# A new order of tiles in the third layer of a four-layer attention and expert kernel

### What is the reference?

```python
xn = _layernorm(x, axis=-1)
x = x + _L2_attn_ref(xn, ...) + _L2_ffn_ref(xn, ...)

def _L2_attn_ref(x, w_qkv, b_qkv, w_out, b_out):
    ...
    q = apply_rope(q)
    k = apply_rope(k)
    w = jnp.einsum('bhqd,bhkd->bhqk', q, k * scale)
    w = jax.nn.softmax(w, axis=-1)
    o = jnp.einsum('bhqk,bhkd->bhqd', w, v)
    o = jnp.swapaxes(o, 1, 2).reshape(B, L, H * Dh)
    return o @ w_out + b_out

def _L2_ffn_ref(hidden_states, ...):          # 8 experts, top 2, hidden size 176
    scores = jax.nn.softmax(x @ gate_w.T, axis=-1)
    topk_w, topk_i = jax.lax.top_k(scores, K)
    topk_w = topk_w / (topk_w.sum(-1, keepdims=True) + 1e-20) * SCALE
    ...
    g = jax.nn.silu(jnp.einsum('td,edf->etf', x, w_gate)) * jnp.einsum('td,edf->etf', x, w_up)
    expert_out = jnp.einsum('etf,efd->etd', g, w_down)
    y = jnp.einsum('te,etd->td', combine, expert_out)
    return y + _swiglu_mlp(identity, sw_gate, sw_up, sw_down)
```

### What was edited?

In the third layer the lists of three engines are reordered. On TensorE the gate tiles F4 to F7 alternate with the maxima M2 to M4, V0 stands ahead of F8 and E2 behind it, the output matmuls Y move from the end of the step to behind F8 and M6, V tiles stand singly between E tiles, and E6 comes ahead of F9. VectorE and ScalarE follow: `rest` stands behind M0, `finish` (the residual after Y) between M6 and M7, and `sum` behind T0. For all layers `places_in_step` changes: a word without a tile on TensorE is now placed halfway between the places of its neighbours that have one; before, it had the place of the one that follows.

```diff
--- before.py
+++ after.py
@@ -90,8 +90,8 @@
     "A0 O0 F0 M0 F1 A1 A3 O1 E0 M1 F2 E1 F3 M2 Y E2 V0 V1 M3 E3 M4 F4 E4 V2 V3 M5 E5 F5 E6 V4 V5 M6 E7 M7 V6 V7 "
     "A2 T0",
     "A0 O0 A1 O1 Y M0 E0 M1 E1 M2 E2 V0 V1 M3 E3 M4 E4 V2 V3 M5 E5 F0 V4 V5 F1 T0 A2",
-    "A0 O0 F0 O1 A1 F1 F2 M0 F3 M1 F4 F5 M2 F6 F7 M3 E0 M4 E1 M5 E2 F8 V0 V1 M6 E3 E4 M7 E5 V2 V3 F9 T0 V4 V5 E6 "
-    "E7 Y V6 V7 A2",
+    "A0 O0 F0 O1 A1 F1 F2 M0 F3 M1 F4 M2 F5 M3 F6 M4 F7 E0 M5 E1 V0 F8 E2 V1 M6 Y E3 V2 E4 V3 M7 E5 V4 E6 F9 T0 "
+    "E7 V5 V6 V7 A2",
     "A0 O0 A1 O1 F0 Y M0 R0 E0 M1 E1 M2 E2 V0 V1 M3 E3 M4 E4 V2 V3 M5 E5 F1 V4 V5 T0 A2",
 ]
 
@@ -111,14 +111,14 @@
 SCALAR_ORDER = [
     "A0 F0 high load on E0 middle F2 E1 E2 router E3 scale F4 E4 E5 F5 E6 E7 oz A2 tokens T0",
     "load A0 on high E0 E1 middle E2 E3 E4 E5 F0 oz F1 T0",
-    "load A0 F0 on F1 high F2 F3 middle F4 F5 F6 F7 E0 E1 router E2 E3 E4 E5 T0 E6 E7 oz",
+    "load A0 F0 on F1 high F2 F3 middle F4 F5 F6 F7 E0 E1 router E2 E3 E4 E5 E6 T0 E7 oz",
     "load A0 on F0 hidden high E0 choice E1 middle E2 E3 E4 E5 oz T0",
 ]
 VECTOR_ORDER = [
     "O0 M0 F1 rest A3 M1 M2 F3 mix0 gate M3 finish M4 mix1 M5 scores0 stats M6 scores1 softmax_in M7 T0 "
     "softmax_out",
     "stats O0 A1 M0 rest finish M1 M2 M3 M4 M5 F0 F1 T0 A2",
-    "stats O0 F0 A1 F1 F2 rest M0 F3 M1 route_in F4 F5 M2 F6 F7 M3 M4 M5 route F8 M6 M7 F9 sum T0 finish A2",
+    "stats O0 F0 A1 F1 F2 M0 rest F3 M1 route_in F4 M2 F5 M3 F6 M4 F7 M5 route F8 M6 finish M7 F9 T0 sum A2",
     "stats O0 A1 finish M0 R0 rest M1 M2 chosen M3 M4 M5 F1 T0 A2",
 ]
 GPSIMD_ORDER = [
@@ -149,12 +149,17 @@
     tensor, own = ORDER[l].split(), order.split()
     if not set(own) & set(tensor):
         return [((i + 0.5) / len(own), l, word) for i, word in enumerate(own)]
-    at, out = 1.0, []
-    for word in reversed(own):
+    at, below, above = 0.0, [], []
+    for word in own:
         if word in tensor:
-            at = min(at, (tensor.index(word) + 0.5) / len(tensor))
-        out.append((at, l, word))
-    return out[::-1]
+            at = max(at, (tensor.index(word) + 0.5) / len(tensor))
+        below.append(at)
+    at = 1.0
+    for i, word in reversed(list(enumerate(own))):
+        if word in tensor:
+            at = min(at, below[i])
+        above.append(at)
+    return [((a + b) / 2, l, word) for a, b, word in zip(below, above[::-1], own)]
 
 
 def words(orders):
```

### What did one profiled run look like?

The page is one execution under the profiler, slowest core; times in us unless marked ns, Lnnn a source line. Parts: engine busy times, 40 slices in busy tenths (PEclk is TensorE's granted clock), DMA queues, the critical chain, the costliest instruction groups (busy, mean ns, idle before and its releaser), DMA issues. The chain is left out here.

```text
span 3907.0 us, 76939 instructions
## 1 busy us (share of the span) xinstructions
PE 3417.6 (87%) x28932; PEld 2516.9 (64%) x28932; DVE 2729.6 (70%) x5417; ACT 1939.7 (50%) x3201; POOL 1391.1 (36%) x1677
## 2 busy tenths in 40 slices
PE   3788878787879999999899999999999998999998
PEld 1555555455556777776677777777777776777776
DVE  5777777777766666666667667667666666777775
ACT  1555545555445555555444444444444444666665
POOL 8878878888751121211110010110110012222221
PEclk8999999999889999999999999999999999999999
DMA  2111111111112332222111111111111112222221
GB/s 83 41 38 44 46 46 45 39 41 44 46 34 71 90 83 70 66 72 63 46 41 47 42 49 37 34 39 35 34 41 33 33 32 58 74 73 73 74 75 47
DMA packets 369985, 202.99 MB, mean 52 GB/s; under 512 B 26960, under 2 KB 367056, under 8 KB 369488
## 3 DMA queue, kind: packets, MB, share of 16 engines
q1 hardware_dynamic: 347088, 181.29, 16.9%
q10 hardware_dynamic: 22528, 16.79, 1.5%
HBM read 28.10 MB, written 16.78 MB: 11 GB/s over the span
## 5 line engine op out<-in xcount | busy, mean ns | idle before, releaser
L1084 DVE TENSOR_REDUCE nm<-ring 128x4 f32<-128x1024 f32 (+1 forms) x896 | 1089.2, 1219 | 337.5 <-PE ring L507 322.1
L828 ACT ACTIVATE prob<-ring 128x1024 f32<-128x1024 f32 x896 | 909.1, 1031 | 682.6 <-PE ring L507 672.3
L507 PE MATMUL ring<-QS,KS 128*128 128x256 bf16 (+1 forms) x4096 | 591.0, 260 | 74.3 <-DVE acc L1135 29.8
L507 PE MATMUL ring<-KS,QS 126*128 126x256 bf16 x4096 | 608.2, 264 | 51.3 <-DVE nm L1084 20.8
L507 PE MATMUL ring<-xnT,w_even 128*128 128x256 f32 x2176 | 522.9, 387 | 32.4 <-DVE nm L1084 19.2
L507 PE MATMUL ring<-constb_sb 128*128 128x256 bf16 x2048 | 479.1, 275 | 27.1 <-DVE nm L1084 13.4
L507 PEld LDWEIGHTS ring<-QS,KS 128*128 128x128 bf16 x4096 | 354.1, 98 | 223.4 <-issue 73.8
L507 PEld LDWEIGHTS ring<-KS,QS 126*128 126x128 bf16 x4096 | 365.4, 100 | 196.3 <-issue 53.6
L507 PE MATMUL pOZ<-prob,V 128*32 128x256 f32 (+1 forms) x8192 | 482.2, 358 | 2.6 <-ACT prob L828 2.6
L507 PEld LDWEIGHTS ring<-xnT,w_even 128*128 128x128 f32 x2176 | 399.8, 192 | 106.6 <-DVE nm L1084 28.1
L1333 POOL TENSOR_TENSOR parts<-res,parts 128x512 bf16<-128x512 f32 x128 | 148.4, 1159 | 642.7 <-ACT parts L809 642.7
(11 more groups left out here) (176 smaller groups left out, 5253.3 us busy)
## 6 DMA issues: line engine op xcount, KB each, us to landing
QS<-parts SPq DMA_DIRECT2D x1152, 64.0 KB
KS<-parts SPq DMA_DIRECT2D x1152, 64.0 KB
xres<-xo SPq DMA_DIRECT2D x96, 128.0 KB, 1.9
x<-xres ACTq DMA_DIRECT2D x96, 128.0 KB, 2.0
x<-x_dram ACTq DMA_DIRECT2D x32, 128.0 KB, 2.1
QS<-nmT SPq DMA_DIRECT2D x256, 8.0 KB, 1.8
out_dram<-xo SPq DMA_DIRECT2D x32, 128.0 KB, 2.0
w_even<-w_dram SPq DMA_DIRECT2D x4, 505.0 KB, 3.7
```

What stands on the lines that cost most here:

```text
L507: return pe.matmul(out, lhsT, rhs, start=start, stop=stop, skip_group_check=loose)
L828: act.activation(B.prob[:, k % PROBS, :], tile[:, :], ACT.Exp, scale=SCALE).then_inc(done, 1)
L1084: dve.tensor_reduce(B.nm[:, b, h0:h0 + heads], tile[:, :].rearrange("p (h k) -> p h k", k=keys), AX.X, ALU.max, negate=True).then_inc(done, 1)
```

### How long did it take before?

| | before |
|---|---|
| median of 3 runs | 3911.24 us (3908.62 to 3911.3) |
| the profiled execution | 3908.83 us |
| its span | 3907.0 us |
| TensorE matmul busy | 3417.6 us, 87% |
| TensorE weight load busy | 2516.9 us, 64% |
| VectorE busy | 2729.6 us, 70% |
| ScalarE busy | 1939.7 us, 50% |
| GpSimd busy | 1391.1 us, 36% |
| mean granted TensorE clock | 0.973 |

### What did the forecast say?

TensorE was taken to bound the third layer: 2.45 us of waits won less 1.2 us of new ones, about 1.2 us per step, times 32 = 38 us, giving 3,873 us, range 3,842 to 3,903 us.

### What happened to the run time?

Faster: a run takes 0.96% less time than it did.

| | before | after |
|---|---|---|
| median | 3909.93 us (4 runs, 3908.40 to 3911.30) | 3870.93 us (4 runs, 3869.04 to 3874.03) |
| ratio, 95% interval | | 0.9904, 0.9889 to 0.9919 |
| span of the profiled execution | 3907.0 us | 3868.5 us |
| mean granted TensorE clock | 0.973 | 0.973 |

A forecast was written before the change was run, and what follows sets the result against it.

The forecast's parts named there:

- The sum: Third layer: at most 2.45 us won per step less 1.2 us of new waits, about 1.2 us net, times 32 = 38 us.
- Waits for the sums vanish: Third layer, TensorE: the 9.0 us per 400 us of waits behind the expert sums were expected to vanish.
- The new waits, 1.2 us per step: Middle of the step: M5 waits for M4's reduction and V0 for ScalarE's first exponent, 0.6 us each, 1.2 us per step.
- Alternating gate tiles with maxima wins part of the waits: Third layer: with gate tiles and maxima alternating, VectorE keeps up; most of the 14.6 us behind maxima was expected to vanish.
- the maxima's share of 14.6 us per 400 us: Third layer: TensorE's waits for ring tiles behind maxima, counted with 9.0 us behind expert sums as at most 2.45 us per step.
- VectorE was to keep up: Pairs of gate tile and maximum: VectorE needs 1.90 us, TensorE 2.18 us, so VectorE does not hold TensorE back.
- a few tenths of leftover waits in the alternation: Alternating gate tiles and maxima: since VectorE keeps up, leftover waits should be a few tenths.
- its slow side: Third layer: eight pairs at 0.2 us and two new waits at 0.9 us make 3.4 against 2.45 us; slower, chance 0.12.
- The layer boundaries, a few us either way: All layers: the new placing of words without a tile only reorders the layer boundaries, worth a few us either way.

### Why was the prediction right, and which of its steps missed?

**The sum.** 3873 us were forecast and 3870.93 us measured (0.9904 of before, 0.9889 to 0.9919). Forecast was a gain of 1.2 us in each of the 32 steps of the third layer; the trace shows 1.09 us, from 41.59 to 40.50 us.

**The main cause.** In the second half of each step TensorE waited 0.38 and 0.56 us for PSUM tiles in which VectorE was still summing the eight expert parts, and 0.52 us for a reduction of maxima that stood behind these sums. The output matmuls, which need no tile of the ring, now stand in this wait, and an exponent tile is made ahead of the second expert tile, so that the end of the step has exponents to work on without them. From the first expert tile to the next step's second gate tile TensorE took 24.00 us before and 22.60 us after. With only this second half of the new order the kernel took 3863.41 us (ratio 0.9883, 0.9866 to 0.9899), with only the first half 3909.35 us (1.0002). Either piece of the second half fails without the other: with the output matmuls put back to the end of the step the time was 3905.13 us, with the output matmuls moved alone 3900.33 us, and with that one exponent tile put back behind the second expert tile 3944.18 us. No run moved just these two pieces together, so what the single value products, the exchange around the first expert tile and the later place of the last sum add is not shown.

**Waits for the sums vanish: right.** Over 400 us they fell from 9.0 to 0.3 us. The tile behind the output matmuls starts after the last sum has been made; with the output matmuls gone from there it waited 0.81 us.

**The new waits, 1.2 us per step: right in sum.** The sixth maximum tile waits 0.44 us for the reduction before it, and the first value product 0.70 us for the first exponent, 1.14 us together; 0.6 us each had been estimated.

**Alternating gate tiles with maxima wins part of the waits: wrong.** The forecast put the maxima's share of 14.6 us per 400 us among the savings of reordering, and VectorE was to keep up, with 1.90 us of work per pair against 2.18 us on TensorE. That step failed: VectorE did not keep up. Its list has the product of a gate tile ahead of the next reduction, and the product waits until ScalarE has made the silu, 0.17 us in one pair and 0.51 us in the next. In all 24 steps inside the layer of the changed kernel each of the last four gate tiles starts 0.05 to 0.06 us after a reduction has ended, the same distance as behind the waits that the profile lists. Two such pairs took 2.33 and 2.28 us, where the first takes 2.17 us. The list of waits shows none of this: ahead of the fifth gate tile only 0.04 us of idle time is recorded and ahead of the other three none, as the modelled end of the matmul before lies behind their start. The fifth gate tile's wait of 0.64 us went down to about 0.2, but TensorE then comes to the next maximum and to the first exponent before they are ready. The part of the step with the alternation takes 17.90 us after and 17.59 us before, and without the alternation, with the rest of the change kept, a step is 40.25 instead of 40.50 us. The maxima's waits that did go for good are those behind the sums: the last maximum tile ahead of the second expert tile had waited 0.52 us and waits no more. So the new waits, which the forecast booked against the whole change, come with the alternation: without it neither the sixth maximum tile nor the first value product has a listed wait, and the old waits of 0.64, 0.27 and 0.39 us stand there instead. The second half won about 1.3 us by itself.

**What the waits saved and the step did not gain.** These are the 24 steps inside the layer, with the same 6961 matmuls each time: the kernel before, the kernel with the second half of the new order alone, and the full change (length of the stretch, then matmul busy with its count, weight loads, VectorE, ScalarE, GpSimd, granted clock).

```profile
2036.46:3035.12 998.66, 920.62 (x6961) 717.43 (x6962) 681.01 (x1728) 433.33 (x600) 105.64 (x145) 1.00 0.14 39
```

```profile
2036.56:3002.94 966.38, 920.75 (x6961) 710.25 (x6962) 678.39 (x1729) 434.28 (x601) 106.00 (x144) 1.00 0.15 41
```

```profile
2036.12:3008.53 972.41, 928.91 (x6961) 709.23 (x6962) 678.92 (x1729) 434.01 (x601) 105.65 (x144) 1.00 0.15 40
```

TensorE's idle time, the stretch less its matmul busy time, was 78.04 us before, 45.63 us with the second half alone and 43.50 us in the full change. The full change thus saved 1.44 us of idle time per step and gained 1.09 us; the 0.35 us between is matmul busy time, which rose from 920.62 to 928.91 us. With the second half alone it did not rise, and the 1.35 us of idle time saved per step were all gained. So this loss, too, comes with the alternation: a gate tile that starts behind such a wait takes 1.83 us to the next tile, where one with no wait ahead of it takes 1.74 us. Value products that stand singly take longer too (0.57 us to the next tile, where two together take 1.00 us), but the same five stand singly in the kernel without the alternation, where the busy time did not rise. The forecast allowed a few tenths of leftover waits in the alternation, and 0.2 us each on its slow side, but had nothing for them in its sum. It also left out 6.9 us of waits in these 24 steps for the product of the shared expert, 0.29 us per step, which are gone from the list after the change. The two omissions partly cancel, and to that extent the nearness of the sum is luck.

**The layer boundaries, a few us either way: right.** The new placing alone gave 3908.28 us (ratio 0.9998, 0.9988 to 1.0008). In the full change the six steps out of the layer gave 11.9 us, some 5 us beyond the gain of the steps; with the new placing alone they gave 3.3 us.

**Busy shares.** TensorE's matmul busy share rose from 87% to 89% of the span, but it would mislead as a measure of the gain. In the 24 steps above, the kernel with the second half alone has less matmul busy time than the full change, 920.75 against 928.91 us, and also the smaller share, 95.3 against 95.5% of its stretch, though its step is 0.25 us shorter. The weight loads, 73.5 against 72.9% of the stretch, stand the right way round. The Trainium skill, page "Perfetto Trace Analysis", section "Identifying the Most-Contended Engine", says that matmul busy time is no good measure of how close TensorE is to its limit, and that the busy share of the weight loads is a better one. These two traces agree.

### What carries over to other kernels?

Where engines share a short ring of buffers in program order, look for work that needs no buffer of the ring and put it right behind the tile whose reader is slowest; then look at what it covered at its old place, since that wait opens again unless something else fills it. Judge each half of a reordering by a stretch between two fixed tiles of the trace: a wait that disappears ahead of an unchanged dependence only comes back at that dependence. Whether another engine keeps pace cannot be read from its own work alone: what it must wait for in the order of its list counts too.

### What was not expected of the hardware?

In the kernel with the exponent tile put back behind the second expert tile, two waits of 1.10 and 0.54 us within 2 us were followed, in three of 24 like steps, by some 7 us at a granted clock near 0.5, and such a step took 45.2 instead of 42.4 us. Other steps with the same two waits kept their clock; why, no run shows. In the kernel after the change no step inside the layer shows this: the longest of its 24 steps took 40.84 us.
